# ScalarE's copies of the running sums moved within a turn of a graph-attention kernel, and the last split of the running maxima moved ahead of the last scores

**Profile.** One profiled execution on the slowest core, in us unless ns is written; L12 is line 12 of the kernel. 1 busy time (PEld: TensorE's weight loads), 2 busy tenths in 40 slices (PEclk: granted clock), 3 DMA queues, 4 the chain that ended last, 5 costly groups with the idle time before them and its releaser, 6 DMA issues.

```text
span 1252.2 us, 20835 instructions
## 1 busy us (share of the span) xinstructions
PE 606.4 (48%) x5439; PEld 495.0 (40%) x5439; DVE 741.0 (59%) x2964; ACT 362.0 (29%) x1391; POOL 882.5 (70%) x872
## 2 busy tenths in 40 slices
PE   0322222110000000004798878899888888889783
PEld 0100000000000000003687667778777767768672
DVE  8964232323313131003688888888887788888756
ACT  0221111110000000001444444444444444444442
POOL 3777777777777777776777777777777777777001
PEclk9999999999999999999778988877877888886766
DMA  9212010101000000007765555555556555556300
GB/s 310 86 27 54 19 41 14 45 10 45 10 10 11 11 10 11 10 11 275 221 171 164 157 161 156 163 165 148 160 164 166 165 157 153 164 164 139 63 2 26
DMA packets 105328, 126.52 MB, mean 101 GB/s; under 512 B 21294, under 2 KB 88716, under 8 KB 103802
## 3 DMA queue, kind: packets, MB, share of 16 engines
q1 hardware_dynamic: 70490, 69.82, 18.7%
q0 software_dynamic: 34432, 52.44, 16.9%
q10 hardware_dynamic: 288, 2.93, 0.6%
HBM read 107.55 MB, written 17.55 MB: 100 GB/s over the span
## 4 chain that ended last, share of the span: by engine, by line
POOL 33%; DVE 26%; issue 19%; PE 9%; ACT 5%; DMA 3%; ACTq 3%; SPq 1%; DVEq 0%; POOLq 0%
POOL sorted_rows L424 33%; DVE acc L1101 7%; DVE weighed L1021 5%; DVE onehot L1004 4%; ACT accs L571 3%; DVE tops L1043 3%; PE psum L691 2%; ACTq L561 2%; PE psum L694 2%; DMA window<-src_table 2%; PE psum L735 1%; SPq L391 1%; DVE hidden L1014 1%; PE psum L672 1%; DVE runs L1053 1%
## 5 line engine op out<-in xcount | busy, mean ns | idle before, releaser
L438 POOL DMA_INDIRECT got<-dst_table,entries x440 | 455.3, 1035 | 138.9 <-issue 122.8
L424 POOL DMA_INDIRECT sorted_rows<-pay,addr x416 | 415.3, 998 | 144.4 <-issue 126.5
L691 PE MATMUL psum<-window,onehot_T 125*128 125x144 bf16 x1320 | 190.3, 264 | 20.4 <-DMA window<-src_table 13.3
L672 PE MATMUL psum<-ident_b,onehot 128*126 128x128 bf16 x440 | 57.2, 267 | 290.4 <-DVE onehot L1004 290.4
L694 PE MATMUL psum<-edge_w,feat_T 100*128 100x144 bf16 x1320 | 191.5, 265 | 0.0
L672 PEld LDWEIGHTS psum<-ident_b,onehot 128*126 128x126 bf16 x440 | 45.5, 176 | 296.9 <-DVE onehot L1004 291.9
L735 PE MATMUL psum<-scaled,onehot_f 128*125 128x65 f32 x880 | 131.4, 304 | 31.6 <-DVE acc L1101 27.6
L868 DVE TENSOR_TENSOR edge_rest<-edges,pay 128x256 f32<-128x256 f32 (+2 forms) x27 | 11.2, 413 | 227.9 <-ACT pay L465 227.9
L735 PEld LDWEIGHTS psum<-scaled,onehot_f 128*125 128x125 f32 x880 | 121.8, 218 | 36.8 <-DVE acc L1101 32.2
L661 PE MATMUL psum<-wp,hcT 65*128 65x480 f32 x50 | 48.5, 1073 | 169.8 <-ACT hcT L478 169.8
L691 PEld LDWEIGHTS psum<-window,onehot_T 125*128 125x128 bf16 x1320 | 120.5, 118 | 25.4 <-DMA window<-src_table 14.0
(11 more groups left out here) (187 smaller groups left out, 943.3 us busy)
## 6 DMA issues: line engine op xcount, KB each, us to landing
window<-src_table SPq DMA_DIRECT2D x440, 108.0 KB
got<-dst_table,entries POOLq DMA_INDIRECT x440
sorted_rows<-pay,addr POOLq DMA_INDIRECT x416, 2.1
entries<-sorted_rows SPq DMA_DIRECT2D x4, 1352.0 KB, 10.9
sorted_rows<-pad_rows SPq DMA_DIRECT2D x2, 1430.0 KB, 12.5
sorted_rows<-pad_rows ACTq DMA_DIRECT2D x2, 1430.0 KB, 14.2
src_table<-tab_split SPq DMA_DIRECT2D x5, 540.0 KB
dst_table<-tab_dst SPq DMA_DIRECT2D x5, 507.8 KB
```

The lines of the kernel that those rows point to most:

```text
L424: g.indirect_dma_start(sorted_rows, bass.IndirectOffsetOnAxis(ap=addr[0:lanes, CUTS[c] + k:CUTS[c] + k + 1], axis=0), pay[s][0:lanes, k, : ...
L438: g.indirect_dma_start(got[s][:, k, :], None, dst_table, bass.IndirectOffsetOnAxis(ap=entries[:, i * OCT + k, C_DST:C_DST + 1].bitcast(U32 ...
L672: t.transpose(onehot_ps[q][:, k % QUAD, :], onehot[i % TURNED][:, k, :], ident_b[:, :])
L691: t.matmul(o, onehot_T[i % TURNED][0:LO, k, :], window[par][0:LO, k, part * H1:(part + 1) * H1], start=(part == 0), stop=False)
```

**Starting point.**

| what | before |
|---|---|
| time, median of 3 runs | 1256.04 us (1252.97 to 1260.65) |
| profiled execution, its own time | 1254.04 us |
| its span | 1252.2 us |
| busy share of the span: VectorE (DVE), ScalarE (ACT), GpSimd (POOL), TensorE (PE) | 59%, 29%, 70%, 48% |
| granted TensorE clock, mean | 0.894 |
| turns in the stretch 700 to 1150 us, by VectorE's scalings of rows | 41 |

**Reference program.**

```python
feat   = concatenate([h[src], edge_weights, h[dst]])          # 64 + 16 + 64
scores = (relu(feat @ W_att1.T + b_att1) @ W_att2.T + b_att2)[:, 0]
m      = segment_max(scores, src)
e      = exp(scores - m[src])
alpha  = e / segment_sum(e, src)[src]
msg    = segment_sum(alpha[:, None] * lin_h[dst], src)         # lin_h = h @ W_lin.T + b_lin
...                                                            # GRU gates from h and msg
return x + where(deg > 0, new_h, h)
```

**Change tried.** ScalarE's step v did the copies of turn v - 5 last, after the running maxima of v - 2. Now the slots are computed between the two halves of the turned tiles, and the copies stand between the f32 one-hots and the running maxima. In VectorE's step the last part of the split running maxima stands before the scores of the last two tiles, not after them.

```diff
@@ -555,7 +555,7 @@
                     act.wait_ge(summed, (i - 1) * 2)
                 s_.activation(scaled[i % 2][:, :, D], power[:, :], ACT.Exp).then_inc(power_ready, 1)
 
-            def keep_accs(i):
+            def slots_of(i):
                 at = []
                 for q in range(2):
                     four = act.value_load(slot_fours[0:1, 2 * i + q:2 * i + q + 1], min_val=0,
@@ -564,6 +564,9 @@
                         at.append(four % SLOT_BASE)
                         four = four // SLOT_BASE
                     at.append(four)
+                return at
+
+            def keep_accs(i, at):
                 if i >= 1:
                     act.wait_ge(accs_kept, i)
                 act.wait_ge(acc_made, (i + 1) * OCT)
@@ -583,16 +586,20 @@
                     score_mid_of(v - 1)
                 if v + 1 < TURNS:
                     keep_turned(v + 1, 0)
+                fifth = 0 <= v - 5 < TURNS
+                at = slots_of(v - 5) if fifth else None
+                if v + 1 < TURNS:
                     keep_turned(v + 1, 1)
                 if last:
                     keep_score_T(v - 1)
                 if before:
                     keep_onehot_f(v - 2)
+                if fifth:
+                    keep_accs(v - 5, at)
+                if before:
                     run_high_of(v - 2)
                     fade_of(v - 2)
                     run_mid_of(v - 2)
-                if 0 <= v - 5 < TURNS:
-                    keep_accs(v - 5)
 
             keep_turned(0, 0)
             keep_turned(0, 1)
@@ -1149,10 +1156,10 @@
                     split_run(v - 2)
                 if now:
                     add_hidden(v, 3)
-                    score_tiles(v, 3)
                 if before:
                     split_run_last(v - 2)
                 if now:
+                    score_tiles(v, 3)
                     mask_scores(v)
                 for _ in accs_of:
                     pass
```

**Outcome.** The kernel now needs 2.6% less time.

| what | before | after |
|---|---|---|
| time, median of 4 runs | 1255.33 us (1252.97 to 1260.65) | 1223.91 us (1222.76 to 1225.39) |
| ratio, 95% interval | | 0.9738 (0.9717 to 0.976) |
| span of the profiled execution | 1252.2 us | 1221.0 us |
| first to last addition to `hidden` on VectorE | 582.4 to 1185.7 us | 582.3 to 1157.5 us |
| start of the last gather on GpSimd | 1157.6 us | 1147.1 us |

The kernel is 2.6% faster (the two medians alone divide to 0.975, inside the interval). The 54.75 turns between the first and the last addition to `hidden` took 603.3 us before and 575.2 us after: 11.02 and 10.51 us a turn. That is 28.1 us of the 31.2 us between the spans; the other 3.1 us come after the last addition, where the last turns drain.

What follows compares the result with a forecast made beforehand. VectorE with ScalarE set the 10.97 us turn before, and GpSimd's gathers would set about 10.5 us after; 0.47 x 50 = 23 us saved from 1256 gives 1233 us, between 1208 and 1252.

Steps and rivals of the forecast that it cites:

- VectorE's wait for ScalarE: On VectorE, before the first part of the scores: 1.22 us a turn, should go, leaving VectorE alone at 9.75 us.
- GpSimd's gathers then set the turn: On GpSimd: eight gathers take 10.0 us undisturbed, 10.9 us with a collision; VectorE at 9.75 us eats GpSimd's lead.
- The early last part of the maxima: On VectorE: gives TensorE its shifts some 0.5 us sooner, which alone ends nothing.
- The collision: On GpSimd: a gather starting as VectorE compares and scales lasts 1.85 us; none gives about 1207 us, one every turn about 1252.
- the half: On GpSimd: assumed share of the 0.9 us collision loss that is paid, making a turn about 10.5 us.
- The sum: Over about 50 steady turns: from 10.97 to about 10.5 us, 0.47 x 50 = 23 us saved, 1256 - 23 = 1233 us.
- The way to slower: On ScalarE, where TensorE runs late: copies delay running maxima and fades by 0.3 us a turn, 16 us, ending at 1272 us.
- the gap: On ScalarE: idle time of 2.46 us a turn waiting for the running maxima, into which the copies (1.54 us) fit.

**Why the prediction was right, and where its sum was short.**

It had three steps: VectorE's wait for ScalarE ends; the kernel gets less than that, because GpSimd's gathers then set the turn; and their pace depends on how they collide with VectorE's comparison and scaling. It gave 1233 us (1208 to 1252); 1223.91 us was measured.

1. **Main cause: ScalarE's copies of the running sums, with their slot arithmetic, stood ahead of the first part of the next scores, and VectorE waited for that part.** The wait was 50.2 us in 450 us before the change, and none is left from 700 to 1120 us after it. With ScalarE's part of the change alone the kernel took 1225.15 us, with VectorE's part alone 1249.79 us, against 1255.65 us before. The early last part of the maxima is worth 0.5% by itself; on top of ScalarE's part it can't be told from nothing. Of ScalarE's work it was the sum that was too much, not the copies by themselves: with the slot arithmetic alone moved ahead and the copies left last, the kernel took 1226.59 us.

2. **The gain is capped by GpSimd, as predicted.** Removing the wait and nothing else would have brought a turn from 10.97 to 9.75 us by the prediction's sum. It came to 10.51 us. With two of eight gathers left out, the changed kernel did reach 9.59 us a turn and 1174.27 us, while the kernel before gained only 0.3% from the same omission (1252.88 us against 1255.65). So the gathers set next to nothing before the change and set the turn after it. The 49.6 us between 1223.91 and 1174.27 are an estimate of what the cap holds back: leaving gathers out also takes away their transfers and collisions, and TensorE's granted clock from 700 to 1100 us was 0.91 there against 0.85. That the transfers and not GpSimd set the pace is unlikely, since they kept up: in the middle of the loop an addition that waited for gathered rows began 3.1 us after the start of the gather it needed.

3. **Why a fully occupied engine was not the bottleneck before.** GpSimd's gathers and the gaps filled its time in both kernels. Before, it worked ahead: its last gather began at 1157.6 us and VectorE's last addition of gathered rows at 1185.7 us, 28.1 us later. After, the two are 1147.1 and 1157.5 us, 10.4 us apart, and 8.0 us of that is the last gather's own time to landing. So 17.7 us of the gain is lead that GpSimd no longer builds up, and 10.5 us is GpSimd itself ending sooner. The lead had grown during the loop before the change: from the first gather of a turn to its first addition it was 11.0 us in the 13th turn and 28.4 us in the last. After the change it was 8.4 and 10.6 us. A busy share can't show that; the wait of the consumer can, and it was absent before (VectorE waited for gathers 3 times, 17.7 us in all, the first rows among them) and stood at 57.0 us in 41 waits after.

4. **The collision came out at the size that was assumed, which was in part luck.** The prediction took half of the 0.9 us that a gather loses if it starts with VectorE's comparison, and no row stood behind the half. All 440 gathers took 455.3 us before and 443.9 us after, against 440 x 0.953 = 419.3 us undisturbed: 36.0 and 24.6 us lost, or 0.65 and 0.45 us a turn. Gathers of over 1.8 us fell from 27 to 5. A gather that starts just after the comparison (900.67 against 900.51 us, before) lasted until the scaling ended, 1.85 us; one that started 0.84 us after the comparison (907.44 against 906.60 us, after) also lasted until then, but lost only 0.23 us. Before the change the worst case kept coming back: in ten turns running, with comparisons from 722.24 to 820.89 us, the gather began 0.15 or 0.16 us after the comparison and lost 0.9 us, and these turns were 10.96 us apart, the time of eight gathers with one such loss. After it the distance changes from turn to turn (0.15 us at 895.04, 0.84 at 906.60, 1.01 at 916.72 us), so most turns lose less. No run here tests why the two engines ran in step before. The Trainium skill, on the page "SBUF — State Buffer", section "SBUF: two separate sides", says that VectorE and GpSimd share a pair of ports as an exclusive lock, that a VectorE instruction with two inputs in SBUF, as the comparison and the scaling have, contends for it with a GpSimd instruction that reads SBUF (a gather takes its row numbers from `entries` there), and that whichever started first keeps the pair while the other is fully blocked. The trace agrees that a gather behind the comparison is held, to 0.02 us after the scaling, and that one which started before it is not: the gather of 906.18 us took 0.96 us. It doesn't show the rest: that comparison took 1.20 us although the gather was still running, and a held gather, which alone takes 0.95 us, ends only 0.02 us after the scaling, so most of its work went on meanwhile. The port itself is not seen in any run here.

5. **What was mis-sized.** The sum took 0.47 us for 50 turns, 23 us. Its turn after the change was right, 10.5 us against 10.51 measured from scaling to scaling. Its turn before the change was too short: 10.97 us is 450 us over a count of 41 scalings, but from the first of these to the last, 40 turns took 444.7 us, 11.12 us each. So a steady turn gained 0.61 us. Over all 54.75 turns the gain was 0.51 us, 28.1 us in all: the first 14 turns, left out as not steady, gained as well, but less (10.50 us a turn before, 10.23 after). The draining turns behind them, which the sum gave nothing, brought 3.1 us (66.5 us from VectorE's last addition to the end before, 63.5 us after).

6. **The way to slower did not show.** It was that the copies, now ahead of the running maxima, would delay them. ScalarE still waits for the maxima, 53.8 / 38 = 1.4 us each time after against 98.5 / 40 = 2.5 us before, so on average the copies fit into the gap with room. Even with the slot arithmetic put in the same place, ahead of the maxima, the kernel took 1222.84 us.

**What to carry to other kernels.**

An in-order engine with work that has no hurry should do it where it waits anyhow, not just ahead of the value that another engine waits for; the register arithmetic ahead of such work counts as well, and moving it alone brought nearly the whole gain here (1226.59 us, against 1223.91 us for the whole change). Before pricing the removal of a wait, find the next engine that has no free time, even if nobody waits for it yet, and size the gain by its pace and by the lead that it has. Leaving out part of that engine's work, before and after, shows cheaply whether it sets the time.

**What the runs showed of the hardware.**

The granted TensorE clock did not fall as the turns grew shorter. Over 700 to 1100 us it was 0.83 before, 0.85 after and 0.91 with two gathers left out (mean of the two levels, 1.2 and 2.4 GHz, against 2.4), with TensorE busy 335, 348 and 359 of 400 us.

The chain after the change, at the last gather (start us, us, what):

```profile
1147.15 8.02 DMA got<-dst_table,entries
```

A gather of 128 rows took 8.0 us from the start of its instruction to landing here, though the instruction itself lasted 0.95 us. This is the end of the loop, and not the rule. In the middle it was shorter: the addition at 904.27 us, which waited for the fourth gather of its turn, began 3.1 us after that gather did:

```profile
901.15 0.95 POOL got L438
```

The lead that GpSimd needs is still most of a turn, since the first addition takes four gathers: from 700 to 1100 us after the change, where VectorE had used the lead up, a turn's first addition began 6.7 to 10.6 us after its first gather.
